# Squares of q and k moved to ScalarE, score banks regrouped from four to three, and a PSUM bank of its own for the FFN's gate

## The chip, the cores and the metric

One Trainium2 chip, one core. Times are device microseconds (us) of one launch of the whole kernel. The engines are called as in the profile: PE is TensorE's matmuls, PEld its weight loads, DVE is VectorE, ACT is ScalarE, POOL is GpSimd, SP is SyncE, which here issues the DMAs.

## The reference

One transformer block over 8 samples of 512 tokens with 128 features. From a small vector per sample come six modulation vectors. Attention and a mixture of experts each work on a modulated layernorm of the residual stream:

```python
h = layernorm(x) * (1 + ca) + sa
x = x + ga * attention(h)
h = layernorm(x) * (1 + cb) + sb
x = x + gb * moe(h)
```

Attention has 16 heads of 64. After an RMS norm of the tokens, q and k are normed per head (each 64-wide piece divided by the root of the sum of its squares, then scaled by a gamma); the scores go through `tanh(sim / 50) * 50`, a scale of 1/8 and a softmax. The mixture has 16 experts with 64 hidden features, of which 4 are taken per token out of 2 of 4 groups, and one shared expert of 128 hidden features. Each expert is `silu(x @ gate) * (x @ up) @ down`.

## The kernel before

**Slots.** Every engine runs a stream written out by hand as `slot(b, h)`, for each sample b and head h; waits on semaphores tie the streams together. A slot of sample b and head h carries stages of several heads at once: the projection of q and k for piece s+12 (s = 16 b + h; one piece is 128 tokens by four heads of q and of k), its sums of squares at s+11, the projection of v for s+8, the norm and the split into two f16 parts at s+7, the transposes of q and k at s+5, the scores of head s+1, the softmax of head s, the values product of head s-1, and the output transposes two or three heads back. In slots h = 7 to 15 of the next sample the FFN of the sample before is done as well, one 128-wide tile of hidden features for each slot (tile = h - 7, nine tiles, the shared expert first). Slots 0 to 3 carry the output projection of the sample before, the residual sum and two layernorms; slots 6 and 7 the routing.

**What each engine does in a slot.** POOL (lines 418 to 472): the squares of a piece (line 431, samples from the second on), the product of k with gamma (L435), the f16 copy `ph` of the probabilities (L442), the norm (L461), the high and low f16 parts of q and k (L466, L470). ACT (lines 495 to 607): the copy of the transposed q and k out of bank M6 (L503), the exponential of the second half of the head (L493), the copy of the projected q and k out of M6 (L548), for the first 27 pieces also their squares out of M6 (L553), the FFN gate's tanh in two halves of 256 tokens (L607), the tanh of the scores in two halves (L484), the copy of v (L570), the exponential of the next head's first half, and in every second slot the copy `OT` of the transposed attention output (L590). DVE (lines 1018 to 1116): the sums over the squares (L1052), the two products of the FFN (L1109, L1115), the low part of v (L1063), the weighting by the router (L1077), the low part `pl` of the probabilities (L1081), the reciprocal and the scaling of the attention output (L1092, L1094), and between them small operations at points 0 to 7 (`between`): a Newton iteration of 10 steps for the inverse roots after every fourth slot's reciprocal (`inverse_roots`, lines 973 to 1002), the layernorms, the routing.

**The PSUM banks before.** There are eight: `S0` and `S1` hold two banks each, one pair for the first half of a head's score tiles and one for the second; `O` the values product; `ACC` the output projection or the FFN's down product; `M6` in turn the transposed q and k, the projected q and k, and the projected v; `M7` everything else that is short-lived: 256 tokens of the FFN's gate beside 256 of its up product, then the same for the other half, then the router's weights spread over the features (`spread`), then the output transposes.

**PE's order in a slot** (lines 670 to 789): in odd slots the FFN's first half, then the eight transposes of q and k (L684), in even slots the FFN's first half, the first pair of score tiles, the down product, the projection of q and k, the FFN's second half, the second pair of score tiles, the projection of v, `spread`, the values product (48 matmuls, L665 to L667), the output transposes. Each engine takes its instructions in order, so a wait holds up all that follows on that engine. `values(b, h)` waits for `pl` of its head, for the scaled output of the head before it, and stands behind `spread`, which waits for DVE's `hidden`.

**The last sample** has FFN and attention slots in which no further q, k or v is projected, and after them `last_features`, which runs the nine FFN tiles of the last sample through the score banks.

## Time and profile before

| what | value |
|---|---|
| three runs, median (lowest to highest) | 1272.75 us (1271.61 to 1275.71) |
| the profiled execution, its own time | 1273.69 us |
| its span from first to last instruction | 1271.9 us |
| mean granted TensorE clock, share of full speed | 0.95 |
| POOL busy | 1055.6 us, 83% |
| PE busy | 1019.0 us, 80% |
| DVE busy | 923.0 us, 73% |
| ACT busy | 888.2 us, 70% |
| the 16 DMA engines, queue 1 | 8.2% |
| each of the middle five samples, from L442 of head 0 to the next such | 143.27 to 143.32 us |

The profile is of one execution. Busy times are unions of instructions; a matmul's duration includes its way through the array, so neighbours overlap and PE's busy time overstates its work. The distance between the starts of two instructions that follow each other without idle time is the better price. In a row of the timeline the first number is the start in us from the span's start, the second the duration, and the square bracket tells how long the engine was idle and what ended it. Names with the buffer number left out stand as out<-in; `xh` in the rows of L607 and L1109 is the scratch that the code calls `th` and `ga_`, `M` is M6 or M7.

### The profile page before, as it was taken

The numbers are of one execution on the slowest core, as the hardware profiler recorded it, in microseconds if no ns is written. First come the engines' busy times: TensorE is split into PE (matmuls) and PEld (weight loads), VectorE is DVE, ScalarE is ACT, GpSimd is POOL, SyncE is SP. The second block draws the span as 40 slices with busy tenths as digits, with TensorE's granted clock in tenths as the row PEclk, the third lists the DMA queues.
The fourth block names the chain that finished last, engine by engine and source line by source line (L and its number), as shares of the span: only waits on it lengthen the run. The fifth ranks groups of instructions, "written<-read, shape, count | busy, mean of one in ns | idle before, by whom it ended". The sixth has DMA issues, their size and how long they took to land. (4 is left out here: it accounts for less than half of the span.)

```text
span 1271.9 us, 27415 instructions
## 1 busy us (share of the span) xinstructions
PE 1019.0 (80%) x10662; PEld 721.3 (57%) x10662; DVE 923.0 (73%) x2029; ACT 888.2 (70%) x1268; POOL 1055.6 (83%) x774
## 2 busy tenths in 40 slices
PE   2467777878898798878898798978898798978767
PEld 2245555556665566556665566656665566655544
DVE  4755566677877878787877878787877877776646
ACT  1368787677778777777778777777778777776511
POOL 2578898899999999999999999999999999993200
PEclk9978898889999999989999999989999999989979
DMA  5001000100010000100010000100010000100000
GB/s 184 0 18 26 18 18 18 34 18 18 2 43 18 18 19 18 44 18 18 2 42 19 19 18 18 43 18 18 2 34 18 18 18 19 34 18 18 1 17 9
DMA packets 19649, 30.16 MB, mean 24 GB/s; under 512 B 2112, under 2 KB 14400, under 8 KB 19392
## 3 DMA queue, kind: packets, MB, share of 16 engines
q1 hardware_dynamic: 19520, 28.40, 8.2%
q8 instruction: 85, 1.39, 0.4%
q14 instruction: 44, 0.36, 0.1%
HBM read 9.52 MB, written 2.10 MB: 9 GB/s over the span
## 5 line engine op out<-in xcount | busy, mean ns | idle before, releaser
L1081 DVE TENSOR_TENSOR pl<-pr,ph 128x2048 f16<-128x2048 f32 x128 | 345.4, 2698 | 14.9 <-POOL ph L442 14.4
L442 POOL TENSOR_SCALAR ph<-pr 128x2048 f16<-128x2048 f32 x128 | 243.3, 1901 | 81.2 <-ACT pr L493 81.2
L493 ACT ACTIVATE pr<-pr 128x1024 f32<-128x1024 f32 x256 | 270.8, 1058 | 0.0
L484 ACT ACTIVATE pr<-S 128x1024 f32<-128x1024 f32 x256 | 261.4, 1024 | 0.4 <-PE S L649 0.4
L665 PE MATMUL O<-Vh,ph 128*128 128x65 f16 x2048 | 214.1, 199 | 4.3 <-DVE O_sb L1094 4.3
L466 POOL TENSOR_SCALAR qks<-qk 128x512 f16<-128x512 f32 x128 | 207.5, 1621 | 11.2
L666 PE MATMUL O<-Vl,ph 128*128 128x64 f16 x2048 | 213.4, 198 | 0.0
L667 PE MATMUL O<-Vh,pl 128*128 128x65 f16 x2048 | 213.2, 199 | 0.0
L648 PE MATMUL S<-QK 128*128 128x512 f16 x512 | 201.9, 394 | 3.5 <-DMA KS<-QK 3.5
L665 PEld LDWEIGHTS O<-Vh,ph 128*128 128x128 f16 x2048 | 195.3, 101 | 9.3 <-issue 4.3
L649 PE MATMUL S<-QK,KS 128*128 128x512 f16 x512 | 199.4, 389 | 0.0
L666 PEld LDWEIGHTS O<-Vl,ph 128*128 128x128 f16 x2048 | 195.3, 102 | 6.4 <-issue 3.1
L470 POOL TENSOR_TENSOR qks<-qk,qks 128x512 f16<-128x512 f32 x128 | 187.8, 1467 | 10.7
L667 PEld LDWEIGHTS O<-Vh,pl 128*128 128x128 f16 x2048 | 195.2, 101 | 0.0
L503 ACT ACTIVATE QK<-M 128x1024 f16<-128x1024 f16 x128 | 131.0, 1023 | 36.6 <-PE M L684 34.5
L431 POOL TENSOR_TENSOR sq<-qk 128x512 f32<-128x512 f32 x101 | 154.2, 1527 | 0.0
L461 POOL TENSOR_TENSOR qk<-qk,hn 128x512 f32<-128x512 f32 x128 | 149.9, 1171 | 4.9 <-DVE hn L999 4.9
L1063 DVE SCALAR_TENSOR_TENSOR Vl<-M,rV,Vh 128x256 f16<-128x256 f32 x120 | 57.7, 481 | 116.0 <-ACT Vh L570 115.2
L1052 DVE TENSOR_REDUCE ss<-sq 128x8 f32<-128x512 f32 x128 | 87.2, 681 | 62.3 <-POOL sq L431 59.5
L625 PE MATMUL M<-wqkv_sb,hQ 128*128 128x512 f32 x128 | 81.1, 633 | 52.8 <-ACT QK L503 28.7
L435 POOL TENSOR_TENSOR qk<-qk,gam 128x256 f32<-128x256 f32 x128 | 100.0, 781 | 26.9 <-ACT sq L553 10.9
L607 ACT ACTIVATE xh<-M 128x256 f32<-128x256 f32 x126 | 48.4, 384 | 93.7 <-PE M L627 89.5
(206 smaller groups left out, 2214.2 us busy)
## 6 DMA issues: line engine op xcount, KB each, us to landing
KS<-QK SPq DMA_DIRECT2D x64, 256.0 KB, 3.7
x_in<-in_x SPq DMA_DIRECT2D x8, 256.0 KB, 3.0
x<-in_x SPq DMA_DIRECT2D x8, 256.0 KB, 3.4
out<-hb SPq DMA_DIRECT2D x8, 256.0 KB, 2.8
pr<-in_wqkv SPq DMA_DIRECT2D x1, 1536.0 KB, 9.1
OT<-in_wg SPq DMA_DIRECT2D x1, 576.0 KB, 11.2
OT<-in_wu SPq DMA_DIRECT2D x1, 576.0 KB, 12.1
wd_sb<-in_wd SPq DMA_DIRECT2D x1, 576.0 KB, 13.0
```

The source lines that it names most:

```text
L431: nc.gpsimd.tensor_tensor(sq[:], qk[:, par, t].rearrange("p r n -> p (r n)"), qk[:, par, t].rearrange("p r n -> p (r n)"), ALU.mult).then_ ...
L442: nc.gpsimd.tensor_scalar(ph[:, h % 2].rearrange("p a q -> p (a q)"), pr[:, h % 2].rearrange("p a q -> p (a q)"), 1.0, 0.0, ALU.mult, ALU. ...
L466: nc.gpsimd.tensor_scalar(qks[:, (h + 7) % 2, :, 0, :], qk[:, par, t].rearrange("p r (h d) -> p (r h) d", d=DH), 1.0, 0.0, ALU.mult, ALU.a ...
L470: nc.gpsimd.tensor_tensor(qks[:, (h + 7) % 2, :, 1, :], qk[:, par, t].rearrange("p r (h d) -> p (r h) d", d=DH), qks[:, (h + 7) % 2, :, 0, ...
L484: nc.scalar.activation(pr[:, k, 2 * u:2 * u + 2, :], S[u][:], ACT.Tanh, scale=QSCALE * QSCALE / SOFTCLAMP).then_inc(tanh_d, 1)
L493: nc.scalar.activation(half, half, ACT.Exp, scale=SOFTCLAMP * DH ** -0.5).then_inc(exp_d, 1)
L648: mm(S[u][:, a, :], QK[:, 1, r, ks], QK[:, 0, r, :], start=True, stop=False)
L649: last = mm(S[u][:, a, :], KS[:, r, ks], QK[:, 0, r, :], start=False, stop=True)
L665: mm(o, ph[:, k % 2, t, qs], Vh[:, t, k, :], start=(t == 0), stop=False)
L666: mm(o[:, 0:DH], ph[:, k % 2, t, qs], Vl[:, t, k, :], start=False, stop=False)
L667: last = mm(o, pl[:, k % 2, t, qs], Vh[:, t, k, :], start=False, stop=(t == NT - 1))
L1081: V.tensor_tensor(pl[:, h % 2], pr[:, h % 2], ph[:, h % 2], ALU.subtract).then_inc(plo_rdy, 1)
```

## The change

- **Squares.** POOL's squares (L431) go. ACT squares every piece, out of the SBUF copy `qk` and no longer out of M6, into a scratch with two buffers; it does so between the copy of v and the second tanh of the scores. DVE's sum and POOL's product with gamma wait for ACT's square. PE's waits for the square of the early pieces become waits for the copy.
- **Score banks.** `S` has three banks. A head's tiles 0 and 1 go to banks 0 and 1, tile 3 to bank 2, and tile 2 to bank 0 again, after the first tanh has read it. The second tanh reads banks 0 and 2. The first pair of the next head waits for both tanhs of this one.
- **The FFN.** The freed bank `GA` holds the gate for all 512 tokens and M7 the up product for all 512. Each tile has six matmuls of 512 columns (twelve of 256 before), one tanh on ACT (two), two products on DVE (four). `th` is a whole row of scratch and is multiplied in place.
- **PE's order.** A slot is now: transposes of q and k, tiles 0 and 1, down product, projection of q and k, gate, up, tile 3, projection of v, tile 2, `spread`, values product, output transposes.
- **ACT's order.** The copy `OT` stands behind the exponential of the next head's first half.
- `last_features` takes banks 0 and 1 for the even tiles, bank 2 and `GA` for the odd ones.

The diff, cut to its core and moved to the left:

```diff
 qk = sb("qk", [P, 2, NT, 2, GW])
-sq = sb("sq", [P, 2 * GW])
+sq = sb("sq", [P, 2, 2 * GW])
 qks = sb("qks", [P, 2, 2 * GH, 2, DH], F16)
...
 cT_sb = sb("cT_sb", [P, SEQ], F16)
-th = sqT[:, 0:SEQ // 2]
-ga_ = sqT[:, SEQ // 2:SEQ]
+th = sqT[:, :]
 hb = sb("hb", [P, SEQ])
...
-S = [ps(f"S{i}", [P, 2, SEQ]) for i in range(2)]
+S = ps("S0", [P, 3, SEQ])
 O = ps("O", [P, SEQ])
 ACC = ps("ACC", [P, SEQ])
 M6 = ps("M6", [P, SEQ])
 M7 = ps("M7", [P, SEQ])
+GA = ps("GA", [P, SEQ])
 T16 = M6[:, :].bitcast(F16).rearrange("p (h t) -> p h t", t=P)
...
             pool.wait_ge(gam_rdy, 1)
-        if act_squares(b):
-            pool.wait_ge(sqa_d, a + 1)
-        else:
-            hold(pool, ss_rdy, a)
-            nc.gpsimd.tensor_tensor(sq[:], qk[:, par, t].rearrange("p r n -> p (r n)"),
-                                    qk[:, par, t].rearrange("p r n -> p (r n)"),
-                                    ALU.mult).then_inc(sq_d, 1)
-            pool.wait_ge(sq_d, a + 1 - SQUARES_ACT)
+        pool.wait_ge(sqa_d, a + 1)
         nc.gpsimd.tensor_tensor(qk[:, par, t, 1], qk[:, par, t, 1], gam[:, GW * g:GW * g + GW],
...
             act.wait_ge(plo_rdy, s - 1)
-        nc.scalar.activation(pr[:, k, 2 * u:2 * u + 2, :], S[u][:], ACT.Tanh,
+        nc.scalar.activation(pr[:, k, 2 * u:2 * u + 2, :], (S[:, 0:2, :], S[:, 0:3:2, :])[u], ACT.Tanh,
                              scale=QSCALE * QSCALE / SOFTCLAMP).then_inc(tanh_d, 1)
...
                              ACT.Copy).then_inc(qk_ev, 1)
-        if isinstance(b, int) and a < SQUARES_ACT:
-            if a:
-                act.wait_ge(ss_rdy, a)
-            nc.scalar.activation(sq[:], proj_banks(b)[0][:], ACT.Square).then_inc(sqa_d, 1)
     if h == 3 and batch(b + 1):
...
         nc.scalar.activation(h2[0][:], up2, ACT.Copy).then_inc(h2_hi, 1)
-    if tile:
-        gate(b, tile, 1)
+    gate(b, tile)
     tanh(b, h, 0)
...
                              scale=rV[:, i:i + 1]).then_inc(v_ev, 1)
-    if tile == 0:
-        gate(b, tile, 1)
+    if live(b, h, 12):
+        par, a = ((h + 12) // GH) % 2, s + 12
+        act.wait_ge(qk_ev, a + 1)
+        if a >= 2:
+            act.wait_ge(ss_rdy, a - 1)
+        nc.scalar.activation(sq[:, a % 2], qk[:, par, i].rearrange("p r n -> p (r n)"),
+                             ACT.Square).then_inc(sqa_d, 1)
     tanh(b, h, 1)
...
             nc.scalar.activation(hV[part][:], hQ[part][:], ACT.Copy).then_inc(hV_rdy, 1)
-    j = (h - 3) // 2
-    if h % 2 and live(b, h, -3):
-        n = PAIRS * b + j
-        act.wait_ge(ot_ps, n + 1)
-        if j == 0 and not first(b, 1):
-            act.wait_ge(wo_ps, b)
-        nc.scalar.activation(OT[:, j % PAIRS, :], M7[:], ACT.Copy).then_inc(ot_rdy, 1)
     if batch(c) and h == 5:
...
-def gate(b, tile, a):
+    j = (h - 3) // 2
+    if h % 2 and live(b, h, -3):
+        n = PAIRS * b + j
+        act.wait_ge(ot_ps, n + 1)
+        if j == 0 and not first(b, 1):
+            act.wait_ge(wo_ps, b)
+        nc.scalar.activation(OT[:, j % PAIRS, :], M7[:], ACT.Copy).then_inc(ot_rdy, 1)
+def gate(b, tile):
     if batch(b - 1) and 0 <= tile < NJ:
-        n = 2 * NJ * (b - 1) + 2 * tile + a
-        act.wait_ge(gu_ps, n + 1)
-        if not isinstance(b, int) or n:
+        n = NJ * (b - 1) + tile
+        act.wait_ge(g_ps, n + 1)
+        if n:
             act.wait_ge(gu_rd, n)
-        nc.scalar.activation(th, M7[:, 0:SEQ // 2], ACT.Tanh, scale=0.5).then_inc(th_d, 1)
+        nc.scalar.activation(th, GA[:], ACT.Tanh, scale=0.5).then_inc(th_d, 1)
...
+def score_tile(k, t, bank):
+    r, ks = k % RING, slice(t * P, (t + 1) * P)
+    mm(S[:, bank, :], QK[:, 1, r, ks], QK[:, 0, r, :], start=True, stop=False)
+    return mm(S[:, bank, :], KS[:, r, ks], QK[:, 0, r, :], start=False, stop=True)
 def scores(b, h, u):
     s, k = HEADS * b + h + 1, (h + 1) % HEADS
-    if k % GH == 0 and u == 0:
-        kb = b if h + 1 < HEADS else b + 1
-        pe.wait_ge(k_swap[k // GH], 32 * kb + 32)
-    if not isinstance(b, int) or s >= 1:
-        pe.wait_ge(tanh_d, 2 * (s - 1) + u + 1)
-    r = k % RING
-    for a in range(2):
-        ks = slice((2 * u + a) * P, (2 * u + a + 1) * P)
-        mm(S[u][:, a, :], QK[:, 1, r, ks], QK[:, 0, r, :], start=True, stop=False)
-        last = mm(S[u][:, a, :], KS[:, r, ks], QK[:, 0, r, :], start=False, stop=True)
-    last.then_inc(s_ps, 1)
+    if u == 0:
+        if k % GH == 0:
+            kb = b if h + 1 < HEADS else b + 1
+            pe.wait_ge(k_swap[k // GH], 32 * kb + 32)
+        if s:
+            pe.wait_ge(tanh_d, 2 * s)
+        score_tile(k, 0, 0)
+        score_tile(k, 1, 1).then_inc(s_ps, 1)
+    if u == 1:
+        pe.wait_ge(tanh_d, 2 * s + 1)
+        score_tile(k, 2, 0).then_inc(s_ps, 1)
...
         last.then_inc(t_ps, 1)
-    if ffn and h % 2 == 0:
-        gate_up(b, tile, 0)
     if h == 2 and batch(b + 1):
         pe.wait_ge(xh_rdy, NT * (b + 2))
         if isinstance(b, int) and b == 0:
-            pe.wait_ge(sqa_d, 12)
+            pe.wait_ge(qk_ev, 12)
         if live(b, h, -3):
...
             if live(b, h, 11):
-                pe.wait_ge(sqa_d, s + 12)
+                pe.wait_ge(qk_ev, s + 12)
         elif live(b, h, 5):
...
             part(wqkv_sb, g, slice(0, 2 * GW))).then_inc(qk_ps, 1)
-    if ffn and tile:
+    if ffn:
+        gate_up(b, tile, 0)
+    if ffn:
         gate_up(b, tile, 1)
     if live(b, h, 1):
-        scores(b, h, 1)
+        score_tile((h + 1) % HEADS, 3, 2)
     if live(b, h, 8):
...
             pe.wait_ge(qk_ev, s + 13)
-            if isinstance(b, int) and s + 12 < SQUARES_ACT:
-                pe.wait_ge(sqa_d, s + 13)
         elif live(b, h, 5):
             pe.wait_ge(t_ev, s + 6)
         mm3(proj_banks(b)[1][:, 0:GW], part(hV, slice(i * P, (i + 1) * P)),
             part(wqkv_sb, g, slice(2 * GW, 3 * GW))).then_inc(v_ps, 1)
+    if live(b, h, 1):
+        scores(b, h, 1)
     if h == 5 and batch(c):
...
-def gate_up(b, tile, a):
-    c = b - 1
+def gate_up(b, tile, up):
+    c, h = b - 1, FFN0 + tile
     w = NJ - 1 if tile == 0 else tile - 1
-    h = FFN0 + tile
-    n = 2 * NJ * c + 2 * tile + a
-    if a == 1:
+    n = NJ * c + tile
+    if n:
         pe.wait_ge(gu_rd, n)
-    elif tile == 0:
+    if tile == 0:
         if first(c):
...
         pe.wait_ge(h2_split, b)
-        if live(b, h, -4):
-            pe.wait_ge(ot_rdy, PAIRS * b + 2)
-    else:
-        if tile == 1:
-            pe.wait_ge(gu_rd, n)
-        else:
-            pe.wait_ge(hj_rdy, (NJ - 1) * c + tile - 1)
-        if h % 2 == 0 and live(b, h, -4):
-            pe.wait_ge(ot_rdy, PAIRS * b + (h - 4) // 2 + 1)
-    q = slice(a * SEQ // 2, (a + 1) * SEQ // 2)
-    mm3(M7[:, 0:SEQ // 2], part(wg_sb, w), part(h2, q))
-    mm3(M7[:, SEQ // 2:SEQ], part(wu_sb, w), part(h2, q)).then_inc(gu_ps, 1)
+    if not up:
+        mm3(GA[:], part(wg_sb, w), part(h2)).then_inc(g_ps, 1)
+        return
+    if tile >= 2:
+        pe.wait_ge(hj_rdy, (NJ - 1) * c + tile - 1)
+    if live(b, h, -4) and (h % 2 == 0 or tile == 0):
+        pe.wait_ge(ot_rdy, PAIRS * b + (h - 4) // 2 + 1)
+    mm3(M7[:], part(wu_sb, w), part(h2)).then_inc(u_ps, 1)
 def spread(b, tile):
     c = b - 1
-    pe.wait_ge(gu_rd, 2 * NJ * c + 2 * tile + 2)
+    pe.wait_ge(gu_rd, NJ * c + tile + 1)
     if tile == 1:
...
     between(b, h, 0)
-    if ffn:
-        hidden(b, tile, 0)
     if live(b, h, 11):
         par, t = ((h + 11) // GH) % 2, (h + 11) % NT
-        if act_squares(b):
-            dve.wait_ge(sqa_d, s + 11 + 1)
-        else:
-            dve.wait_ge(sq_d, s + 11 + 1 - SQUARES_ACT)
-        V.tensor_reduce(ss[:, par, t, :], sq[:].rearrange("p (h d) -> p h d", d=DH),
+        dve.wait_ge(sqa_d, s + 11 + 1)
+        V.tensor_reduce(ss[:, par, t, :], sq[:, (s + 11) % 2].rearrange("p (h d) -> p h d", d=DH),
                         AX_X, ALU.add).then_inc(ss_rdy, 1)
     between(b, h, 1)
     between(b, h, 2)
-    if ffn and tile:
-        hidden(b, tile, 1)
+    if ffn:
+        hidden(b, tile)
     between(b, h, 3)
...
-def hidden(b, tile, a):
+def hidden(b, tile):
     c = b - 1
-    n = 2 * NJ * c + 2 * tile + a
-    q = slice(a * SEQ // 2, (a + 1) * SEQ // 2)
+    n = NJ * c + tile
     dve.wait_ge(th_d, n + 1)
-    if not isinstance(b, int) or n:
-        dve.wait_ge(gu_rd, n)
-    done(V.scalar_tensor_tensor(ga_, th, 1.0, M7[:, 0:SEQ // 2], ALU.add, ALU.mult))
-    if a == 0 and tile >= 2:
+    done(V.scalar_tensor_tensor(th, th, 1.0, GA[:], ALU.add, ALU.mult))
+    if tile >= 2:
         dve.wait_ge(hj_rdy, (NJ - 1) * c + tile - 1)
-    if a == 0 and tile == 1:
+    if tile == 1:
         dve.wait_ge(stored, 16 * b)
-    dst = hb if tile else hj[:, 0]
-    settled().scalar_tensor_tensor(dst[:, q], ga_, 0.5, M7[:, SEQ // 2:SEQ], ALU.mult,
-                                   ALU.mult).then_inc(gu_rd, 1)
+    dve.wait_ge(u_ps, n + 1)
+    dst = hb[:] if tile else hj[:, 0]
+    settled().scalar_tensor_tensor(dst, th, 0.5, M7[:], ALU.mult, ALU.mult).then_inc(gu_rd, 1)
```

## Rows read from the trace of the kernel before

**Rows 1.** Busy time of the engines, from the page

```profile
PE 1019.0 (80%) x10662; PEld 721.3 (57%) x10662; DVE 923.0 (73%) x2029; ACT 888.2 (70%) x1268; POOL 1055.6 (83%) x774
```

**Rows 2.** Windows by sample: length, busy PE, PEld, DVE, ACT, POOL; clock

```profile
87.83:221.26 133.43, 98.39 (x1168) 68.62 (x1167) 79.20 (x143) 108.83 (x149) 117.41 (x82) 0.91 0.08 19
...
510.25:653.52 143.27, 122.53 (x1340) 88.15 (x1339) 111.81 (x249) 109.35 (x157) 136.36 (x100) 0.98 0.08 22
...
1083.41:1204.02 120.61, 100.14 (x1135) 69.20 (x1135) 87.54 (x181) 83.22 (x112) 75.24 (x53) 0.94 0.07 19
```

**Rows 3.** Timeline of POOL in slot seven of sample four

```profile
574.44 1.90 POOL L442 TENSOR_SCALAR ph<-pr 128x2048 f16<-128x2048 f32 x1
...
577.44 2.54 POOL L466 TENSOR_SCALAR qks<-qk 128x512 f16<-128x512 f32 x1
...
581.18 1.04 POOL L431 TENSOR_TENSOR sq<-qk 128x512 f32<-128x512 f32 x1
...
582.30 0.73 POOL L435 TENSOR_TENSOR qk<-qk,gam 128x256 f32<-128x256 f32 x1
...
582.99 1.90 POOL L442 TENSOR_SCALAR ph<-pr 128x2048 f16<-128x2048 f32 x1
```

**Rows 4.** Timeline of POOL in sample one

```profile
187.42 1.90 POOL L442 TENSOR_SCALAR ph<-pr 128x2048 f16<-128x2048 f32 x1
...
194.83 1.90 POOL L442 TENSOR_SCALAR ph<-pr 128x2048 f16<-128x2048 f32 x1
...
197.83 0.62 POOL L466 TENSOR_SCALAR qks<-qk 128x512 f16<-128x512 f32 x1
```

**Rows 5.** Durations of ACT's early squares: least, median, most

```profile
L553 ACT ACTIVATE sq<-M x27: 579/591/606, 30.1 to 205.7; 128x512 f32<-128x512 f32 x27
```

**Rows 6.** Timeline of PE in FFN slots of sample four

```profile
611.14 0.19 PE L665 MATMUL O<-Vh,ph 128*128 128x65 f16 x1
...
612.58 0.63 PE L634 MATMUL M<-ident,O_sb 128*128 128x128 f32 x4
...
613.05 0.61 PE L684 MATMUL M<-ident,qks 128*128 128x128 f16 x8
...
614.78 0.39 PE L648 MATMUL S<-QK 128*128 128x512 f16 x1
...
615.66 1.02 PE L882 MATMUL ACC<-hj,wd_sb 128*128 128x512 f32 x2
...
617.21 0.28 PE L625 MATMUL M<-h,wg_sb 128*128 128x256 f32 x1
...
617.93 0.39 PE L648 MATMUL S<-QK 128*128 128x512 f16 x1
```

**Rows 7.** Timeline of ACT in the same slots

```profile
617.41 0.60 ACT L548 ACTIVATE qk<-M 128x512 f32<-128x512 f32 x1 [0.19 <-PE M L627]
...
619.36 0.48 ACT L570 ACTIVATE Vh<-M,rV 128x256 f16<-128x256 f32 x1
...
619.73 1.02 ACT L484 ACTIVATE pr<-S 128x1024 f32<-128x1024 f32 x1
```

**Rows 8.** Timeline of DVE around a Newton iteration in slot eight

```profile
585.62 2.43 DVE L1081 TENSOR_TENSOR pl<-pr,ph 128x2048 f16<-128x2048 f32 x1
...
588.34 0.20 DVE L994 TENSOR_TENSOR O<-ss,O 128x32 f32<-128x32 f32 x1
...
591.04 0.41 DVE L1094 TENSOR_TENSOR O_sb<-O,rd 128x256 f32<-128x256 f32 x1
```

**Rows 9.** Waits in sample one: total, times, longest

```profile
POOL ph L442 <- ACT pr L493: 17.8, 5, 4.7
...
ACT sq L553 <- DVE ss L1052: 11.3, 3, 4.4
```

**Rows 10.** Timeline of ACT in slot one of sample four

```profile
518.82 1.65 ACT L512 ACTIVATE xh<-x_in,nb,hn 128x128 f32<-128x128 f32 x4 [1.45 <-DVE nb L1002]
...
520.85 1.01 ACT L484 ACTIVATE pr<-S 128x1024 f32<-128x1024 f32 x1
```

More of the change, by code:

```diff
@@ L56 @@
 NORM_MIN = 1e-12
-SQUARES_ACT = HEADS + 11
 RING = 2 * GH
@@ L360, in live @@
             return not isinstance(b, int) or 0 <= HEADS * b + h + ahead < LAST
-        def act_squares(b):
-            return isinstance(b, int) and b < 1
         def batch(b):
@@ L497, in slot @@
                     tile = h - FFN0
-                    gate(b, tile, 0)
                     if live(b, h, 5):
@@ L673, in slot @@
                     ffn = batch(c) and 0 <= tile < NJ
-                    if ffn and h % 2:
-                        gate_up(b, tile, 0)
                     if live(b, h, 5):
@@ L762, in slot @@
                         last.then_inc(lg_ps, 1)
-                    if ffn and tile == 0:
-                        gate_up(b, tile, 1)
                     if ffn and tile:
@@ L1067, in slot @@
                                                ALU.mult, ALU.subtract).then_inc(v_evac, 1)
-                    if ffn and tile == 0:
-                        hidden(b, tile, 1)
                     between(b, h, 4)
@@ L1135, in last_features @@
                             dve.wait_ge(l_h, j - 1)
-                        done(V.scalar_tensor_tensor(g, pr[:, 0, j % 2, :], 1.0, S[j % 2][:, 0, :], ALU.add, ALU.mult))
+                        done(V.scalar_tensor_tensor(g, pr[:, 0, j % 2, :], 1.0, (S[:, 0, :], S[:, 2, :])[j % 2], ALU.add, ALU.mult))
                         if j == 1:
@@ L1143, in last_features @@
                             dve.wait_ge(l_hj, j - 2)
-                        settled().scalar_tensor_tensor(product if j else hj[:, 0], g, 0.5, S[j % 2][:, 1, :], ALU.mult,
+                        settled().scalar_tensor_tensor(product if j else hj[:, 0], g, 0.5, (S[:, 1, :], GA[:])[j % 2], ALU.mult,
                                                        ALU.mult).then_inc(l_h, 1)
```

16 lines of the change are left out of this document (7 added, 9 removed).

## The prediction

> **What bounds it now.** I read the busy times first [rows 1]: POOL leads, but no engine is over 83%, so the average names no bound. The windows by sample come next [rows 2]. In sample four POOL is busy 136.36 of 143.27 us, PE 122.53, DVE 111.81, ACT 109.35; the other middle samples have the same length. In the last full window, sample eight, POOL is busy for only 75.24 of 120.61 us: there something else sets the pace. The timeline of POOL [rows 3] shows how the middle samples run: from one `ph` to the next 8.55 us (582.99 - 574.44) without a gap. So POOL's own work is the bound there, and the rest of the 8.95 us of a mean slot (143.27 / 16) are slots with another split to do and some where it waits for ACT.
>
> **POOL's part of the change.** A square takes 1.04 us, and the next instruction starts 1.12 us after it [rows 3]. The change removes 101 of them, all after the start of sample two. Without the square a slot is 8.55 - 1.12 = 7.43 us. That can be checked: in sample one the squares are on ACT already, and `ph` follows `ph` after 7.41 us [rows 4]. The slot of [rows 3] holds an instruction of 2.54 us, L466, which takes 0.62 elsewhere [rows 4]: it stood still while DVE ran `pl`. Some POOL instruction of each slot pays this 1.9 us, and with the square gone another one pays it, as sample one's 7.41 us show. So POOL saves 1.12 us a slot and no more.
>
> The Trainium skill, page "SBUF — State Buffer", section "Who interferes with whom", states that a DVE instruction with two SBUF inputs and a GpSimd instruction that reads SBUF exclude each other for the whole instruction, whoever comes first. `pl` has two such inputs, and the trace agrees. By the page's list of groups, where the square has a mean of 1.53 us, 101 of them would give back 154 us; by the rule the lock is paid by a neighbour, and 101 x 1.12 = 113 us is all there is.
>
> If POOL stayed the bound everywhere, a sample would take 143.27 - 16 x 1.12 = 125.4 us. I don't think that it does, and go through the others.
>
> **PE.** Prices as distances between starts [rows 6]: values product 1.44 (612.58 - 611.14), output transposes 0.47, two score tiles 0.88 (615.66 - 614.78), down with the projection of q and k 1.55 (617.21 - 615.66), half an FFN tile 0.72 (617.93 - 617.21), so a tile 1.44. The six matmuls of 512 columns have the columns of twelve of 256; I cost that edit at nothing, bounded by -0.2 us a tile (fewer fixed parts) and +0.2. The transposes are eight of 0.61 together, about 0.45 when followed; the projection of v is six passes' half of a half tile, 0.36; `spread` about 0.22. Sum for an FFN slot: 0.45 + 1.76 + 1.55 + 1.44 + 0.36 + 0.22 + 1.44 = 7.22, in odd slots 7.69, mean 7.46. That is POOL's 7.43 again: PE has no slack to hide a new wait in.
>
> And there is one. Tile 2 needs bank 0, so PE now stops until the first tanh of the same head is read. From PE to ACT a hand-over takes 0.2 us (617.41 - 617.21) [rows 6, 7]; from ACT to PE I take 0.05, bounded by the same 0.2. From the start of PE's transposes in a slot the chain is then: transposes seen by ACT at 0.65, copy and exponential, each of 128x1024 as the tanh and 0.9 us apart, to 2.5; PE's projection of q and k done at 2.9 (0.45 + 0.88 + 1.55), ACT's copy of it from 3.1, the gate's tanh from 3.7 (PE's gate is done at 3.6), the score tanh 0.5 later, 4.2, for 1.02 [rows 7]: done at 5.2. PE, by its sums, has the up product done at 4.3, tile 3 at 4.8 and the projection of v at 5.1, less what overlaps at each change, so 4.9. It waits 0.3 us, then tile 2 takes 0.44. For the second tanh this is hidden: behind the first stand the copy of v (0.37 to the next start [rows 7]) and the square (0.59 by itself [rows 5], 0.50 to the next start), together 0.87, against 0.05 + 0.44 + 0.2 for the tile and two hand-overs. So ACT doesn't wait and PE waits 0.3: an FFN slot is 7.75 us on average.
>
> **ACT.** 16 squares add 8 us to 109.35, merging the gate's tanhs saves under 1 (half a fixed part in nine slots): 117 of whatever the sample takes, 7.3 a slot. It is no bound, if nothing holds it. In sample one, ACT's square waited for DVE's sum of the piece before (11.3 us, up to 4.4 at once), held bank M6 meanwhile, and POOL waited 17.8 us for ACT's exponentials [rows 9]. With two scratch buffers and the square taken from SBUF both waits should nearly go.
>
> **DVE.** Two products of 512 for four of 256 save 0.3 us in each of nine slots. The Newton iteration is what counts. It starts at 588.34 and the scaled output comes at 591.04 [rows 8], 5.4 us after `pl` began. In the new order the gate's product can't start before 4.2 in a slot; from there DVE needs 1.4 (products), 0.5 (v), 0.6 (weighting), 2.5 (`pl`), 0.2, 3.1 (Newton, scaled output), 0.4, 0.6 (sum): it is free again at 13.5, and with slots of 7.75 the next product was due at 11.9. `spread` waits for it, and behind `spread` stands the values product. So the slot after each of the two iterations among the FFN slots is about 2 us longer (0 if the later slots take it up, 2.5 at the most).
>
> **Slots 0 to 2** are no POOL slots. In slot one ACT waits for DVE's `nb` until 518.82, and its first tanh ends at 521.86 [rows 10]. The old order ran the second pair of scores during that wait; the new one leaves tile 2, the output projection and the values product for after the tanh. That costs up to the 0.88 of two tiles, in two slots at the most; from POOL, earlier by 1.12, about 0.5 comes back. I take +0.4 (bounds -1 and +1.8).
>
> **The sum for a middle sample.** FFN slots: now 653.52 - 574.44 = 79.1 us [rows 2, 3]; new 9 x 7.75 + 2 x 2 = 73.8, which saves 5.3. Slots 3 to 6: up to 4 x 1.12 = 4.5, less what the first layernorm and routing steps on DVE hold, so 4.0. Slots 0 to 2: -0.4. Together 8.9, and for six samples 53 us. Sample one: 133.43 us now; 16 x 7.41, a split of 1.2 and a few waits, 122.5: 11 us. Sample eight: four slots at 1 us, and eleven slots of a mean of 7.8 us that POOL doesn't bound, where gate and up product now have a bank each and ACT's exponential no longer stands behind `OT`; I estimate 0.7 us each, 12 in all. Start and `last_features`: nothing, within 3. The sum is 76 us: 1273.7 - 76 = 1197.7 in the profiled execution, whose own time is 0.9 us above the median; I give 1197 us.
>
> **The rivals.**
>
> *POOL remains the bound* (0.14). DVE's late product is taken up in the slots between, and PE's wait falls into gaps. For it: scratch and probabilities have buffers for two heads, and POOL's row of 8.55 us goes on without a gap over a slot that ends in a Newton iteration's work on DVE [rows 3, 8], so the buffers do take up much. Six samples x 17.9 = 107, plus 11 and 12: 1144 us.
>
> *The FFN slots gain nothing* (0.21). The work of sample eight ran at 8.04 us a slot with POOL half idle [rows 2]; if the DVE to PE chain through M7 (products, `spread`, weighting, transposes, `OT`) sets 8.5 to 8.9 us wherever the FFN is, only slots 3 to 6, sample one and 3 us at the end are left: 24 + 11 + 3 = 38, 1236 us.
>
> *The three banks make it slower* (0.10). The handover tanh, tile 2, values is new in every slot, on an engine that has 7.46 us of work. Its price is the wait for the tanh. It decides at 8.95 - 7.46 = 1.5 us: if ACT reaches the first tanh that late (because the gate, which now stands ahead of it on all tiles, or the copy of q and k comes late), every slot is as long as now. At 1.8 us a slot is 9.3, a middle sample 148.8, and six of them cost 33 us: 1307 us. Against it speaks that in [rows 7] ACT waited only 0.19 us for the projection, the one hand-over ahead of its first tanh, and ran its second 0.37 us after the copy of v began.
>
> *The gain is eaten exactly* (0.05): the squares leave POOL, but waits of another kind fill the same 1.12 us, or ACT, which is given the work, delivers `ph`'s input that much later: 1273 us.
>
> **How the numbers follow.** My forecast has 0.50, with a range of its own of 1170 to 1222 from the bounds above (two iterations at 0 or 2.5 us, PE's wait 0 to 0.6, slots 0 to 2, sample eight 4 to 18 us). The range for 8 in 10 has to take in the fast rival and most of the slow forecast: 1140 to 1244. Beyond it lie the slower rival, the even one, and the tails. A measurement of this kernel can tell about 0.3%, 3.8 us, from no change. Faster by more than that: 0.50 + 0.14 + 0.21 and 0.01 of the rest, 0.86. Within: 0.05. Slower: 0.09.
>
> **What would show each step.** POOL: no L431 row, slots of 7.4 to 8 us with idle time in front of `ph`, ended by ACT, in all samples; POOL still busy over 95% in the middle would mean the first rival. PE: a row of the score matmul that waits for ACT's tanh, 0.3 us in a mean slot; at 1.5 and more the slower rival is right. DVE: after each Newton iteration an idle time of PE before `spread`, ended by the gate's product, of about 2 us; none would take 24 us off the forecast. ACT: squares of 0.6 us with no wait in front, the second tanh directly after. Sample one near 122.5, middle ones near 134, from `ph` to `ph`. I'd be wrong in the mechanism, not in a size, if sample four took over 140 us, or if its FFN slots were unchanged while the others shrank.

## The result and the profile after

The changed kernel takes 1211.46 us (median of 4 runs, 1209.52 to 1216.50) against 1272.26 before: a ratio of 0.9523, interval 0.9489 to 0.9557. It is 61 us faster, where the prediction had 76 (1197 us). The profiled execution is the fastest of the four, 1209.52 us with a span of 1207.8; beside the 1273.7 us of the profiled execution before it is 64 us, and the parts below add up to that.

The page, its busy times and some groups (line, engine, operation, out<-in, count, busy, mean ns, idle time before and its releaser):

```profile
PE 1003.5 (83%) x10284; PEld 673.2 (56%) x10284; DVE 894.2 (74%) x1903; ACT 931.1 (77%) x1306; POOL 904.7 (75%) x673
...
L429 POOL TENSOR_SCALAR ph<-pr 128x2048 f16<-128x2048 f32 x128 | 243.3, 1901 | 176.4 <-ACT pr L480 176.3
...
L627 PE MATMUL S<-QK 128*128 128x512 f16 x512 | 198.5, 388 | 47.0 <-ACT pr L471 39.2
```

Beside [rows 1]: POOL falls from 83 to 75% and from first place, and stands 176 us in front of `ph` for ACT's exponential. PE now leads, and has a new wait: its score tile waits for ACT's tanh (L471), 39 us in all.

The windows, from one `ph` to another: sample one; sample four; its slots 0 to 2, 3 to 6, 7 to 15; sample eight. Columns as in [rows 2]:

```profile
80.36:202.99 122.63, 95.28 (x1144) 61.49 (x1143) 82.94 (x143) 108.96 (x150) 117.57 (x82) 0.97 0.08 21
...
477.37:613.68 136.31, 121.10 (x1286) 82.14 (x1284) 106.78 (x231) 115.98 (x163) 112.37 (x82) 0.99 0.09 23
...
477.37:505.61 28.24, 25.83 (x253) 16.35 (x252) 19.57 (x41) 21.43 (x32) 20.07 (x16) 1.00 0.19 48
505.61:538.04 32.43, 25.74 (x311) 17.55 (x309) 25.66 (x76) 30.73 (x45) 31.75 (x23) 1.00 0.07 18
538.04:613.68 75.64, 69.53 (x725) 48.24 (x724) 61.55 (x117) 63.82 (x87) 60.55 (x46) 0.98 0.06 15
...
1025.06:1140.85 115.79, 97.48 (x1092) 64.12 (x1091) 81.88 (x163) 85.88 (x109) 71.75 (x47) 0.97 0.08 20
```

Against [rows 2], the 64.1 us off the span are these: the start up to the first `ph` -7.5 (80.36 for 87.83), sample one -10.8, the six middle samples -40.1 together (sample four -7.0), sample eight -4.8, the rest -0.9. Inside sample four slots 0 to 2 go from 27.23 to 28.24 us, slots 3 to 6 from 36.96 to 32.43, slots 7 to 15 from 79.08 to 75.64. POOL is busy for 82% of sample four and 96% of sample one.

The waits of sample four (engine, what it waits for: total, times, longest):

```profile
POOL ph L429 <- ACT pr L480: 20.0, 8, 4.4
...
PEld S L627 <- ACT pr L471: 7.2, 16, 1.0
...
PE S L627 <- ACT pr L471: 3.1, 7, 0.8
```

The timeline in sample four and in sample eight: PE except where ACT or POOL is named:

```profile
499.63 0.39 PE L627 MATMUL S<-QK 128*128 128x512 f16 x1 [0.30 <-ACT pr L471]
...
541.68 0.38 PE L627 MATMUL S<-QK 128*128 128x512 f16 x1
541.90 0.38 PE L628 MATMUL S<-QK,KS 128*128 128x512 f16 x1
544.71 0.49 PE L697 MATMUL ACC<-ident,cs 128*32 128x128 f16 x4 [2.44 <-DVE cs L1272]
...
546.58 0.63 PE L612 MATMUL GA<-h,wg_sb 128*128 128x512 f32 x1
547.01 0.63 PE L613 MATMUL GA<-h,wg_sb 128*128 128x512 f32 x1
...
581.63 1.02 ACT L471 ACTIVATE pr<-S 128x1024 f32<-128x1024 f32 x1
...
582.32 0.28 PE L614 MATMUL M<-wqkv_sb,hV 128*128 128x256 f32 x1
582.71 0.39 PE L627 MATMUL S<-QK 128*128 128x512 f16 x1
...
592.51 0.39 PE L833 MATMUL M<-cT_sb,expand 128*128 128x512 f16 x1 [1.55 <-DVE hb L1089]
...
602.20 2.78 POOL L422 TENSOR_TENSOR qk<-qk,gam 128x256 f32<-128x256 f32 x1
...
607.88 0.62 ACT L560 ACTIVATE sq<-qk 128x512 f32<-128x512 f32 x1
608.40 1.01 ACT L471 ACTIVATE pr<-S 128x1024 f32<-128x1024 f32 x1
...
609.79 0.73 POOL L422 TENSOR_TENSOR qk<-qk,gam 128x256 f32<-128x256 f32 x1
...
1059.59 1.65 ACT L515 ACTIVATE xh<-x,nb,rs 128x128 f32<-128x128 f32 x4 [1.70 <-DVE nb L1185]
1061.14 1.00 ACT L471 ACTIVATE pr<-S 128x1024 f32<-128x1024 f32 x1
...
1062.20 0.61 PE L627 MATMUL S<-QK 128*128 128x512 f16 x1 [4.58 <-ACT pr L471]
1062.60 0.63 PE L628 MATMUL S<-QK,KS 128*128 128x512 f16 x1
...
1069.53 1.90 POOL L429 TENSOR_SCALAR ph<-pr 128x2048 f16<-128x2048 f32 x1 [5.91 <-ACT pr L480]
```

Five things are to be seen. Tile 2 waits for the first tanh. The seven waits of the PE row above lie in slots 0 to 6 (0.30 us in slot 2, 0.82 at the most). In the FFN slots, which the prediction spoke of, no bracket shows the wait, since the modelled end of the matmul before covers it; the weight load of a score tile does wait for the tanh (the PEld row), and in slot twelve tile 2 starts 0.06 us after the tanh's end (582.71 against 581.63 + 1.02) and 0.39 us after the last pass of the projection of v, whose passes start 0.12 apart. So the wait is some 0.27 us there, close to the 0.3 predicted. `spread` waits 1.55 us after a Newton iteration (592.51). ACT's square (607.88) and the second tanh run with no wait in front. In slot eight PE stands 2.44 us for the router's weights `cs` (0.65 us in the kernel before), and the matmuls after that follow each other in 0.43 us, where 0.23 is usual: neither was foreseen. And in slot four of sample eight PE stands 4.58 us for the first tanh, because ACT waits for the residual layernorm on DVE ahead of it; the two matmuls of the tile then start 0.40 us apart, and POOL waits 5.91 us for its next probabilities.

### The profile page after: what moved, and what is told of

It reads as the page before. It is cut to its first block and busy times, and to the rows that moved or that the text cites. A ratio compares the mean times of both kernels' runs of the same rounds, so it can differ in the third digit from the quotient of the medians.

```text
span 1207.8 us, 26437 instructions
## 1 busy us (share of the span) xinstructions
PE 1003.5 (83%) x10284; PEld 673.2 (56%) x10284; DVE 894.2 (74%) x1903; ACT 931.1 (77%) x1306; POOL 904.7 (75%) x673
## 5 line engine op out<-in xcount | busy, mean ns | idle before, releaser
L471 ACT ACTIVATE pr<-S 128x1024 f32<-128x1024 f32 x256 | 261.4, 1021 | 8.1 <-PE S L628 6.7
L658 PE MATMUL O<-Vh,ph 128*128 128x65 f16 x2048 | 205.1, 196 | 5.6 <-DVE O_sb L1070 5.6
L659 PE MATMUL O<-Vl,ph 128*128 128x64 f16 x2048 | 205.2, 195 | 0.0
L660 PE MATMUL O<-Vh,pl 128*128 128x65 f16 x2048 | 205.2, 196 | 0.0
L422 POOL TENSOR_TENSOR qk<-qk,gam 128x256 f32<-128x256 f32 x128 | 172.8, 1350 | 17.4 <-ACT sq L560 9.3
L453 POOL TENSOR_SCALAR qks<-qk 128x512 f16<-128x512 f32 x128 | 168.8, 1319 | 11.2
L457 POOL TENSOR_TENSOR qks<-qk,qks 128x512 f16<-128x512 f32 x128 | 167.9, 1312 | 10.7
L448 POOL TENSOR_TENSOR qk<-qk,hn 128x512 f32<-128x512 f32 x128 | 136.4, 1065 | 7.1 <-DVE hn L982 7.1
L534 ACT ACTIVATE qk<-M 128x512 f32<-128x512 f32 x128 | 76.2, 596 | 61.0 <-PE M L614 57.6
L627 PEld LDWEIGHTS S<-QK 128*128 128x128 f16 x512 | 49.7, 97 | 124.7 <-ACT pr L471 72.6
L1082 DVE SCALAR_TENSOR_TENSOR xh<-xh,GA 128x512 f32<-128x512 f32 x63 | 43.2, 685 | 70.7 <-ACT xh L594 70.7
```

Source lines behind the costliest of these rows:

```text
L422: nc.gpsimd.tensor_tensor(qk[:, par, t, 1], qk[:, par, t, 1], gam[:, GW * g:GW * g + GW], ALU.mult).then_inc(kg_d, 1)
L453: nc.gpsimd.tensor_scalar(qks[:, (h + 7) % 2, :, 0, :], qk[:, par, t].rearrange("p r (h d) -> p (r h) d", d=DH), 1.0, 0.0, ALU.mult, ALU.a ...
L457: nc.gpsimd.tensor_tensor(qks[:, (h + 7) % 2, :, 1, :], qk[:, par, t].rearrange("p r (h d) -> p (r h) d", d=DH), qks[:, (h + 7) % 2, :, 0, ...
L471: nc.scalar.activation(pr[:, k, 2 * u:2 * u + 2, :], (S[:, 0:2, :], S[:, 0:3:2, :])[u], ACT.Tanh, scale=QSCALE * QSCALE / SOFTCLAMP).then_ ...
L627: mm(S[:, bank, :], QK[:, 1, r, ks], QK[:, 0, r, :], start=True, stop=False)
L658: mm(o, ph[:, k % 2, t, qs], Vh[:, t, k, :], start=(t == 0), stop=False)
```

## The experiments

All are compared with the kernel before on the same chip (medians of 1273.2 to 1274.3 us); times are medians of 4 runs.

**The squares alone** (the kernel before, squares by ACT out of SBUF into two buffers, old banks and order):

```diff
-        sq = sb("sq", [P, 2 * GW])
+        sq = sb("sq", [P, 2, 2 * GW])
...
-                            hold(pool, ss_rdy, a)
-                            nc.gpsimd.tensor_tensor(sq[:], qk[:, par, t].rearrange("p r n -> p (r n)"),
...
+                        pool.wait_ge(sqa_d, a + 1)
...
+                        nc.scalar.activation(sq[:, a % 2], qk[:, par, i].rearrange("p r n -> p (r n)"),
+                                             ACT.Square).then_inc(sqa_d, 1)
```

> The kernel before with the squares alone moved: by ACT from SBUF, two scratch buffers, between the copy of v and the second tanh; banks, FFN halves and orders as before. My account (POOL's 1.12 us a slot is freed, but the chain through M7 then sets the pace of the FFN slots): 1222 to 1245 us, sample one at 122 to 124 us as in the changed kernel, slots 0 to 2 at about 27.5 us a sample. Rival, the squares alone are the whole gain: 1205 to 1215 us. Rival, the squares alone bring nothing since ACT now delays the second tanh: 1265 us and more.

1225.25 us, ratio 0.9618 (0.9604 to 0.9632), as expected, and its slots 0 to 2 are 1.1 us shorter than expected. Its windows of sample four (slots 0 to 2, slots 7 to 15):

```profile
481.96:508.34 26.38, 24.64 (x251) 16.15 (x250) 17.40 (x36) 21.54 (x32) 22.03 (x16) 1.00 0.19 51
540.87:621.06 80.19, 71.39 (x776) 53.09 (x777) 63.43 (x136) 64.47 (x94) 62.53 (x46) 0.98 0.06 15
```

So 49 us of the gain come with the squares alone. But the FFN slots of sample four take 80.19 us (78.91 in sample five, at full clock) against 79.08 before: with the old banks, the FFN slots together gain nothing from them. Slots seven, ten, twelve and fourteen are about 1 us shorter (7.5 to 7.6 us, from 8.5 to 8.6), and slots nine and thirteen, those after the Newton iterations, take it back (10.76 and 11.29 in sample five, from 9.60 and 9.49).

**The banks and the order alone** (the changed kernel, with the squares from piece 28 on back on POOL):

```diff
+                        if a >= HEADS + 11:
+                            pool.wait_ge(ss_rdy, a - 1)
+                            nc.gpsimd.tensor_tensor(sq[:, a % 2], qk[:, par, t].rearrange("p r n -> p (r n)"),
+                                                    qk[:, par, t].rearrange("p r n -> p (r n)"),
+                                                    ALU.mult).then_inc(sqa_d, 1)
                         pool.wait_ge(sqa_d, a + 1)
...
-                    if live(b, h, 12):
+                    if live(b, h, 12) and s + 12 < HEADS + 11:
```

> The changed kernel with the squares of all pieces from the 28th on back on POOL (two scratch buffers kept): banks, FFN, orders as changed. My account (POOL is the bound again, 8.55 us a slot): 1262 to 1275 us, POOL over 94% busy in the middle samples, each 142 to 145 us. Rival, the new banks and order carry the gain: under 1245 us. Rival, the three score banks cost something that the squares hide: over 1280 us.

1251.75 us, ratio 0.9835 (0.9818 to 0.9851): 1.6% faster, more than expected and less than the rival. The middle samples did as expected; sample four:

```profile
492.30:635.02 142.72, 122.60 (x1284) 83.07 (x1284) 110.53 (x231) 109.87 (x148) 136.38 (x99) 0.98 0.09 22
```

POOL is the bound again (136.38 us busy, as in [rows 2]). The rest came in stages that the expectation had left out: the start has its first `ph` at 79.65 us (-8.2), sample one takes 125.27 (-8.2), sample eight 115.24 (-5.4). The start of the squares-alone kernel is as early (80.1), and what the two have in common is the early squares: their new source, second buffer and later place on ACT, and PE's waits on them that went. The start's 7.5 us come from there; which of these gave them was not tried apart.

**POOL's work less** (15/16 of the product of k with gamma left out), to see whether POOL binds anything:

```diff
-                        nc.gpsimd.tensor_tensor(qk[:, par, t, 1], qk[:, par, t, 1], gam[:, GW * g:GW * g + GW],
+                        nc.gpsimd.tensor_tensor(qk[:, par, t, 1, 0:16], qk[:, par, t, 1, 0:16], gam[:, GW * g:GW * g + 16],
```

> The changed kernel with 15/16 of POOL's product with gamma left out (some 0.6 us of POOL a slot). POOL is the bound of sample one (slots of 7.42 us) and of none of the others: sample one shorter by 5 to 9 us, the middle ones by 0 to 1.5 each, 1195 to 1206 us. Rival, POOL still sets the pace of the middle samples too: 7 us less in each, under 1170 us.

1212.03 us, ratio 0.9523 (0.9498 to 0.9548), slower than expected. Samples one and four, and slot eight of sample four:

```profile
79.43:197.01 117.58, 94.09 (x1118) 60.57 (x1117) 80.68 (x142) 107.42 (x148) 109.69 (x81) 0.96 0.09 22
...
540.76:553.53 12.77, 11.92 (x88) 8.18 (x89) 8.29 (x22) 6.94 (x10) 4.92 (x6) 0.73 0.00 1
473.54:611.37 137.83, 122.03 (x1286) 82.88 (x1284) 106.61 (x231) 116.03 (x163) 104.50 (x82) 0.98 0.09 22
```

Sample one gains 5.0 us, so there POOL is the bound. Middle samples gain nothing and get 1.5 us longer. Their slots 10 to 15 are as long as before to 0.02 us, so POOL isn't the bound there. It is in a few others: slots three and six are 0.5 us shorter (8.15 and 8.17 us), slot seven 0.3. Slot eight takes that back, since PE waits for DVE's `cs` all the same (3.2 us, where the changed kernel has 2.44), and goes to 12.77 us at a clock of 0.73 (10.58 at 0.87 in the changed kernel); in samples three, five and seven the clock fell in slots four and five. So the granted clock is something to look at.

**A shorter Newton iteration** (the changed kernel; six of the ten steps left out in slots 8 and 12):

```diff
-                    newton(X, T, Y, range(10))
+                    newton(X, T, Y, range(4) if norms and not tokens else range(10))
```

> The changed kernel with six of the ten Newton steps left out in slots 8 and 12 (the norms of two of four groups of heads are then inexact); each step takes 0.23 us of DVE. If the late product behind the iteration is exposed as the prediction has it, slot 13 is 1.4 us shorter and slot 9 by 0.2 to 1.4: 1193 to 1203 us. Rival, the iteration is taken up by the slots that follow: 1208 to 1212 us.

1204.68 us, ratio 0.9459 (0.9445 to 0.9473), just outside the range expected. The timeline of PE shows the same `spread` as above:

```profile
590.20 0.39 PE L833 MATMUL M<-cT_sb,expand 128*128 128x512 f16 x1 [0.18 <-DVE hb L1089]
```

The wait is 0.18 us instead of 1.55, and slot 13 takes 8.28 instead of 9.66: the chain from Newton to product to `spread` is shown, at 1.4 us for six steps. Slot nine is 0.2 us shorter (8.35 to 8.14), and 0.7 where slot eight held the clock in both kernels (8.87 to 8.15, sample three). In six samples that makes 9 to 13 us, and the program gained 6.8. In four of the six the clock fell in slots four and five (8.4 to 8.7 and 9.5 us there, for 7.48 and 7.63 in sample four of the changed kernel).

**The router's transposes after tile 2** (instead of ahead of the projection of q and k in slot eight), to take the 2.44 us away:

```diff
-                    if h == FFN0 + 1 and batch(c):
-
-                        pe.wait_ge(cs_rdy, b)
-                        for t in range(NT):
...
                         scores(b, h, 1)
+                    if h == FFN0 + 1 and batch(c):
+
+                        pe.wait_ge(cs_rdy, b)
+                        for t in range(NT):
```

> The changed kernel with the four transposes of the router's weights in slot 8 moved from before the projection of q and k to after tile 2. In the changed kernel PE stands 2.44 us there for DVE and then runs some 3 us at half clock. If that wait is exposed: the slot is shorter by 2.4 to 3.9 us in seven samples, 1184 to 1195 us. Rival, the wait only moves to spread or to the values product, since DVE is late anyway: 1206 to 1212 us.

1209.05 us, ratio 0.9497 (0.9483 to 0.9511), no clear gain. The expectation missed; the time lies in the rival's range, but the way to it was another. Slots four, five, eight and nine of sample four:

```profile
515.18:523.72 8.54, 6.83 (x73) 4.95 (x74) 5.13 (x15) 6.94 (x11) 7.34 (x7) 0.80 0.01 2
523.72:533.19 9.47, 8.24 (x83) 6.29 (x82) 6.70 (x16) 7.29 (x11) 7.47 (x5) 0.82 0.01 2
549.31:557.58 8.27, 7.54 (x82) 4.78 (x81) 7.18 (x14) 6.14 (x8) 7.42 (x7) 1.00 0.01 2
557.58:566.68 9.10, 8.02 (x85) 5.66 (x84) 8.30 (x18) 7.41 (x10) 5.40 (x6) 1.00 0.01 2
```

Slots eight and nine went from 18.93 to 17.37 us, and what they gave, slots four and five took back, which nothing in the edit touches: their clock was 0.80 and 0.82. Two middle samples of this kernel in which the clock held took 134.8 and 135.1 us, two with such slots 137.2 and 137.7. Where the clock held, then, the move is worth some 0.7 us a sample (18.06 us for slots eight and nine at full clock in the kernel with fillers below, against 17.37).

**The same with a filler** (eight matmuls into the gate's bank in slot four, read by nobody, where PE otherwise stands):

```diff
+                    if h == 4 and batch(c):
+                        for _ in range(8):
+                            mm(GA[:], ident16[:], expand[:, 0:4, :].rearrange("p j f -> p (j f)"), start=True, stop=True)
```

> The router's transposes moved behind tile 2 as in e3_router_later, and in slot 4 eight matmuls into the idle gate bank that nobody reads, before the projection of v, where PE otherwise stands for over 2 us. If the half clock that follows this stand is what the moved transposes lost (samples of 137 to 139 us with a drop of the clock in slots 4 and 5, of 134.8 without): no drop there, samples at 134 to 135.5 us, 1196 to 1204 us. Rival, the drops are not tied to PE's stand: 1206 to 1212 us.

1199.66 us, ratio 0.9418 (0.9397 to 0.9440), as expected: with more work and no other edit, 9.4 us less. Slot four keeps 7.48 us in all middle samples; slot five, without a filler, still fell in two (9.15 us).

**Fillers alone** (the changed kernel in its own order; eight in slot four, three in slot five, ten in slot eight):

```diff
+                def filler(n):
+
+                    for _ in range(n):
+                        mm(GA[:], ident16[:], expand[:, 0:4, :].rearrange("p j f -> p (j f)"), start=True, stop=True)
...
+                        pe.wait_ge(gu_rd, NJ * c + 1)
+                        filler(10)
                         pe.wait_ge(cs_rdy, b)
...
+                    if h in (4, 5) and batch(c):
+                        filler(8 if h == 4 else 3)
```

> The changed kernel with matmuls that nobody reads, into the idle gate bank, wherever PE stands for long: eight in slot 4, three in slot 5, ten in slot 8 ahead of the router's transposes. No order is changed, no work taken away. If the half clock after a stand is a cost of its own: no sample but the first two with a clock under 0.95 in a slot, middle samples at 134.3 to 135.5 us, 1196 to 1204 us. Rival, the drops cost nothing beyond the stand: 1209 to 1214 us.

1203.16 us, ratio 0.9445 (0.9431 to 0.9459), as expected. Slot eight in the timeline of PE, and the windows of sample four and its slot eight:

```profile
542.20 2.32 PE L627 MATMUL GA<-expand,ident 128*128 128x512 f16 x10
544.80 0.40 PE L704 MATMUL ACC<-ident,cs 128*32 128x128 f16 x4 [0.28 <-DVE cs L1281]
...
545.92 0.40 PE L612 MATMUL GA<-h,wg_sb 128*128 128x512 f32 x1
546.16 0.39 PE L613 MATMUL GA<-h,wg_sb 128*128 128x512 f32 x1
```

```profile
477.46:612.91 135.45, 124.03 (x1307) 83.08 (x1305) 107.61 (x231) 115.94 (x163) 110.38 (x83) 1.00 0.09 23
...
545.55:554.74 9.19, 8.64 (x84) 5.71 (x83) 7.06 (x15) 6.92 (x9) 5.38 (x6) 1.00 0.01 2
```

The wait for `cs` ends at the same point of the slot as without fillers; but PE worked until then, the clock is 1.00, the gate's matmuls follow in 0.24 us, and the slot takes 9.19 us instead of 10.58. With fillers no slot of samples three to seven is below full clock. The program is 8.3 us faster; in the profiled executions these five samples together take 7.6 us less, 1.5 each, and that is the price of the half clock in them.

The changed kernel itself shows the same without any edit. In sample three PE stands as long for `cs`, the clock holds, and slot eight takes 9.20 us:

```profile
409.25 0.40 PE L697 MATMUL ACC<-ident,cs 128*32 128x128 f16 x4 [2.43 <-DVE cs L1272]
...
409.99:419.19 9.20, 8.64 (x84) 5.73 (x83) 7.07 (x15) 6.90 (x9) 5.37 (x6) 1.00 0.01 2
```

**Four banks outside the FFN slots** (the gate's bank is a fourth bank for scores where no FFN runs; tiles 2 and 3 then go ahead of the projection of v without a wait):

```diff
-        S = ps("S0", [P, 3, SEQ])
+        S = ps("S0", [P, 4, SEQ])
...
-        GA = ps("GA", [P, SEQ])
+        GA = S[:, 3, :]
...
-                    if live(b, h, 1):
+                    if live(b, h, 1) and spare(b, h):
+                        score_tile((h + 1) % HEADS, 2, 2)
+                        score_tile((h + 1) % HEADS, 3, 3).then_inc(s_ps, 1)
+                    elif live(b, h, 1):
                         score_tile((h + 1) % HEADS, 3, 2)
```

> The changed kernel, but in the slots without FFN work the idle gate bank serves as a fourth score bank: tiles 2 and 3 go to banks 2 and 3 before the projection of v, with no wait for the first tanh. If that wait holds up PE in slots 0 to 3, these shrink by 1 to 1.8 us a sample (with the old banks slots 0 to 2 took 26.4 us, with three banks 28.2): 1197 to 1205 us. Rival, the wait is hidden by ACT's chain anyway: 1208 to 1213 us.

1185.52 us, ratio 0.9312 (0.9293 to 0.9332), better than expected. Slots 0 to 2 and all of sample four, and slot four of sample eight:

```profile
472.61:499.00 26.39, 24.94 (x253) 16.27 (x252) 17.88 (x37) 21.55 (x32) 20.07 (x15) 1.00 0.19 51
...
472.61:605.69 133.08, 118.17 (x1286) 80.99 (x1284) 106.89 (x231) 115.83 (x163) 112.54 (x82) 1.00 0.09 23
...
1036.38:1043.89 7.51, 5.04 (x71) 3.52 (x71) 4.91 (x10) 6.71 (x11) 4.67 (x6) 1.00 0.01 2
```

The ring of three, with the order that it forces, costs 1.85 us in slots 0 to 2 of a sample (28.24 against 26.39; the kernel with the squares alone, with its four banks, has 26.38), and 3.2 us in slot four of sample eight (10.74 against 7.51). Slot eight is shorter too (8.50 against 9.20 at full clock). From sample three to seven no slot is below full clock any more. So the 26 us are not all the ring's: samples three to seven give 19.5 in the profiled execution, of which 7.6 are the half clock as the fillers priced it, and sample eight gives 5.1.

**Four banks and the router later**, without and with the filler of slot four. With the filler, the eight matmuls go into a bank that here holds a score tile, so that tile of slot four is lost; that changes values, not work.

```diff
                         scores(b, h, 1)
+                    if h == FFN0 + 1 and batch(c):
+
+                        pe.wait_ge(cs_rdy, b)
+                        for t in range(NT):
```

> The fourth score bank outside the FFN (e5_four_banks) and the router's transposes behind tile 2 (e3_router_later), no filler. With e5_four_banks no sample but the second had a drop of the clock, so here the moved transposes should give what they are worth: slots 8 and 9 at 15.4 us together (17.4 in e5_four_banks), 2 us in each of seven samples, 1170 to 1174 us. Rival, as in e3_router_later the drops come back elsewhere: 1180 to 1188 us.

> Four score banks outside the FFN, the router's transposes behind tile 2 and the filler in slot 4, together. If the three add up: 1186 to 1197 us. If the drops of the clock turn up elsewhere: 1197 to 1207 us.

1172.19 us, ratio 0.9201 (0.9188 to 0.9215) without filler, as expected, and 1172.44, ratio 0.9204 (0.9189 to 0.9220) with it, 14 us under what was expected of it. The edit that gave nothing clear by itself now gives 13 us (1185.52 to 1172.19). One reason is that no clock falls after it in samples three to seven, and a filler has nothing left to mend there. The other is not the clock's: at full clock the move takes 1.9 us off slots eight and nine here (17.38 to 15.44 in sample four), against 0.7 with three banks. Sample four takes 131.17 us without filler.

**The values product ahead of `spread`** in slots 9 and 13 (from the kernel just shown), to give PE work during the wait after Newton:

```diff
+                    first_values = ffn and h in (FFN0 + 2, FFN0 + 6) and live(b, h, -1)
+                    if first_values:
+                        values(b, h)
```

> e9_banks_router with the values product ahead of spread in the slots after the two Newton iterations (9 and 13), where spread waits for DVE's late product. If that wait is what makes slot 13 9.7 us long: 0.5 to 1.5 us less in slot 13, 0 to 0.5 in slot 9, 1160 to 1168 us. Rival, the scaled output of the head before is as late as the product, so that the values product waits in its place: no change against e9_banks_router.

1176.13 us, ratio 0.9231 (0.9215 to 0.9246), a loss of 4 us where I expected a gain. Slot 13 went from 9.68 to 9.27 us, slot 9 from 7.98 to 8.59, and sample eight grew by 3.1. The traces show why slot 9 got longer. The first row is from the kernel just shown, the second from this one:

```profile
544.37 0.39 PE L839 MATMUL M<-cT_sb,expand 128*128 128x512 f16 x1 [0.29 <-DVE hb L1095]
...
546.20 0.69 DVE L1062 TENSOR_TENSOR hj<-hb,M 128x512 f32<-128x512 f32 x1 [1.11 <-PE M L842]
```

The wait of PE that the edit took away was 0.29 us in this slot. In its place `spread` comes behind the values product, and DVE's weighting, and with it `pl` and the next head's values, waits 1.11 us for it. In sample eight slots nine and thirteen are 0.8 us longer each, and slot eight fell to a clock of 0.81 (9.21 us for 7.64).

## Why the prediction was partly right

- **POOL** was right. No square is left on it, middle slots are 7.4 to 7.6 us where nothing else holds them, and in front of `ph` POOL waits for ACT (20.0 us in sample four). The lock went to a neighbour: L422 takes 2.78 us in one slot and 0.73 in the next. The rule quoted from the Trainium skill, page "SBUF — State Buffer", holds in this trace.
- **PE** was right. With the output transposes in odd slots and the wait for the tanh the prediction has 7.52 us in even FFN slots and 7.99 in odd ones, mean 7.75. Measured are 7.60 to 7.61 in slots 10, 12 and 14 and 8.13 in slot 11. The wait for the first tanh came, about 0.27 us in an FFN slot.
- **DVE's late product** was right in mechanism and too large in size. Slot 13 takes 9.66 us, 1.5 more than slot 11, the odd slot with nothing in it, and four Newton steps instead of ten take 1.38 of that away. Slot 9 is 0.7 us longer than slot 11 at full clock (8.87), and the same edit takes that away. So the two iterations cost 2.3 us a sample (1.54 and 0.74) and not 4. What takes their place are two terms that the sum did not have: slot eight, where PE stands for `cs`, takes 9.20 us instead of 7.60 even at full clock, and slot 15, in which DVE also does the sums of the next layernorm, takes 8.70 (8.12 in sample seven, where it has none to do). That the FFN slots come within 1 us of the sum is in part luck: 1.7 us too much for Newton stand against 2.2 that were left out.
- **The middle samples** are the step that was mis-sized: -8.9 us each predicted, -6.4 measured (samples three to seven: mean 143.30 before, 136.93 after). Part by part, at full clock, from the kernel with fillers: FFN slots 74.79 us instead of 73.8, slots 0 to 2 28.23 instead of 27.6 (+1.0 us, not +0.4), slots 3 to 6 32.43 instead of 33.0. That makes -7.8. The remaining 1.5 us are half clock, one stretch in each sample and two in sample seven, in slot eight, four or five. The sum had no term for that. The kernel before has such stretches too: its slots 3 to 6 of sample four ran at a mean clock of 0.91.

```profile
537.48:574.44 36.96, 27.98 (x324) 20.48 (x324) 29.10 (x80) 28.62 (x42) 35.96 (x27) 0.91 0.06 16
```

  But POOL is busy for 35.96 of these 36.96 us: it set the pace, and a slower PE cost nothing. The change took this cover away. I priced PE's work from rows at full clock and took the stands of PE for idle time that costs only itself.
- **Sample eight** was the worst: -12 us predicted, -4.8 measured. Its slot four alone grew by 4.0 us (6.73 to 10.74), by the mechanism that I had described for slots 0 to 2: tile 2 behind the tanh, behind a layernorm's wait on ACT. A clock of 0.68 in that slot adds to it (10.04 us at 0.83 in the kernel with fillers). The prediction did not ask which other slots have that wait. All else in it gave 8.8 us.
- **Sample one** was right (122.5 predicted, 122.63). **The start** was costed at nothing, within 3, and gave 7.5 us. In the sum it makes up for the 7 us that sample eight missed, which is luck.
- **The rivals.** That POOL stays the bound fell: 82% busy, and with less work on it the middle samples got no shorter. That three banks are slower fell: the wait is 0.3 us, not 1.5; yet a fourth bank outside the FFN takes 26 us off (1211.46 to 1185.52), at most 18 of them not by the clock, so the ring does cost, in the slots with little work. That the gain is eaten exactly fell with the 61 us. That the FFN slots gain nothing is true of the squares alone; the gate's own bank and the new order gave 4.1 us a sample there at full clock (78.91 to 74.79). It came in the slots after the Newton iterations and in slot eleven: slot nine 10.76 to 8.87, slot thirteen 11.29 to 9.67, slot eleven 8.66 to 8.13. Which of these two edits gave it was not tried apart.

In sum: the middle samples were forecast with 13 us too much gain, sample eight with 7, the start with 7.5 too little; 76 less 12.5 and the rounding is the 64 of the profiled executions.

## What to carry to other kernels

Once the engine that bound a kernel is relieved, every wait of TensorE that it covered counts, and counts more than its length where the clock falls after it: look at the granted clock slot by slot before and after, not only at busy time. A ring of buffers that is just long enough in the full slots should be tried where there is little other work, as in the last sample, since there the consumer's own waits reach the producer. And a resource that one phase needs can be lent to another phase outside it; here that gave 26 us on top of the change's 61, some 8 of them through the clock.
